# The set-up of a two-layer graph network shared out anew over the engines, its fills behind its stores, and the first loads of the message stage issued in it

**Profiler page.** How to read it: one execution, slowest core, us unless ns; L and a number is a source line. 1 busy time by engine, 2 the same in 40 slices (tenths; PEclk the granted TensorE clock), 3 DMA queues, 4 the chain that set the end, 5 groups by cost and what they waited for, 6 DMA issues and landing times. The chain is left out here.

```text
span 4094.3 us, 57203 instructions
## 1 busy us (share of the span) xinstructions
PE 2191.7 (54%) x18002; PEld 1401.3 (34%) x18002; DVE 2561.7 (63%) x4987; ACT 1001.6 (24%) x2288; POOL 2325.2 (57%) x2177
## 2 busy tenths in 40 slices
PE   3444454445544554454454455455547846665887
PEld 2222122222222222222222222333326745554776
DVE  6555565555555555455455455555447769998888
ACT  3111111111111111111111111111114766663101
POOL 1666565656666565554454545455452348886876
PEclk8767777767677777777677776777667557777999
DMA  8333334222222232222232222333216559998998
GB/s 216 112 99 99 99 102 119 76 68 80 77 69 75 79 92 88 90 87 90 88 97 86 90 91 90 98 100 101 92 47 214 169 179 359 355 362 340 400 406 335
DMA packets 261217, 605.84 MB, mean 148 GB/s; under 512 B 112848, under 2 KB 130128, under 8 KB 248376
## 3 DMA queue, kind: packets, MB, share of 16 engines
q1 hardware_dynamic: 186330, 385.45, 29.8%
q0 software_dynamic: 67488, 210.15, 13.8%
q10 hardware_dynamic: 7205, 7.74, 0.7%
HBM read 403.92 MB, written 199.25 MB: 147 GB/s over the span
## 5 line engine op out<-in xcount | busy, mean ns | idle before, releaser
L1332 POOL DMA_INDIRECT region_rows<-x_space,pos x1664 | 1648.6, 991 | 1345.4 <-DVE x_space L1237 835.2
L1128 PE MATMUL ps_cnt<-ident,work 128*128 128x128 f32 x832 | 187.6, 367 | 1028.3 <-DVE work L1228 856.3
L1035 ACT CAST x_space<-ps_cnt 128x512 bf16<-128x512 f32 x208 | 121.7, 585 | 2281.5 <-PE ps_cnt L1128 1155.3
L1128 PEld LDWEIGHTS ps_cnt<-ident,work 128*128 128x128 f32 x832 | 123.1, 185 | 1238.6 <-issue 1238.6
L1121 PE MATMUL ps_fx<-work,w_wf 128*128 128x512 f32 x416 | 299.6, 804 | 401.9 <-ACT work L1026 329.9
L1208 DVE TENSOR_REDUCE run<-ps_rank 128x98 f32<-128x392 f32 x208 | 116.7, 561 | 615.7 <-issue 611.2
L1233 DVE TENSOR_TENSOR work<-ps_cnt,x_space 128x512 f32<-128x512 f32 x208 | 143.9, 692 | 461.3 <-ACT x_space L1035 377.2
L1217 DVE TENSOR_REDUCE rank<-work 128x8 f32<-128x784 f32 x208 | 323.7, 1556 | 21.8 <-DVE work L1213 0.5
L1114 PE MATMUL ps_fx<-work,x_space 128*64 128x512 bf16 x1248 | 262.0, 491 | 32.9 <-issue 31.9
L1091 PE MATMUL ps_th<-x_space,w_wf 128*128 128x512 f32 x416 | 271.0, 737 | 15.5 <-DMA x_space<-rbf 8.2
L1121 PEld LDWEIGHTS ps_fx<-work,w_wf 128*128 128x128 f32 x416 | 78.7, 233 | 533.0 <-ACT work L1026 366.7
(11 more groups left out here) (276 smaller groups left out, 5255.2 us busy)
## 6 DMA issues: line engine op xcount, KB each, us to landing
tmp_space<-key_rows SPq DMA_DIRECT2D x98, 576.0 KB
x_space<-rbf SPq DMA_DIRECT2D x104, 512.0 KB
tmp_space<-rel_rows SPq DMA_DIRECT2D x104, 512.0 KB
region_rows<-x_space,pos POOLq DMA_INDIRECT x1664
tmp_space<-region_rows SPq DMA_DIRECT2D x48, 441.0 KB, 4.0
tmp_space<-region_rows SPq DMA_DIRECT2D x25, 588.0 KB
region_rows<-x_space SPq DMA_DIRECT2D x12, 1176.0 KB
tmp_space<-region_rows SPq DMA_DIRECT2D x25, 539.0 KB, 4.5
```

The costliest lines, as they stand in the source:

```text
L1128: last = e.transpose(ps_cnt[:, t * P:(t + 1) * P], product[:, t * P:(t + 1) * P], ident[:, :])
L1332: e.indirect_dma_start(out=region_rows, out_offset=bass.IndirectOffsetOnAxis(ap=pos[j][:, t:t + 1], axis=0), in_=rows_f[j][:, t, :], in_of ...
```

**Timings so far.**

- time, median of 3 runs: 4102.08 us (4076.07 to 4122.6)
- profiled execution, its time: 4096.21 us
- its span, mean granted TensorE clock: 4094.3 us, 0.731
- busy: PE, DVE, ACT, POOL: 2191.7, 2561.7, 1001.6, 2325.2 us
- scatter (L1332), 1664 transfers: 94.8 to 3064.4 us
- GpSimd TENSOR_TENSOR, 128x576 f32 (L1908): mean 1,722 ns
- VectorE TENSOR_TENSOR, 128x512 f32 (L1233): mean 692 ns
- set-up, VectorE's last instruction: begins at 67.05 us

**Reference program.**

```python
def L0(x, i, j, rbf, Wf1, bf1, Wf2, bf2, Wl, bl, gamma, beta):
    Wxh = x @ Wl.T + bl
    h = silu(rbf @ Wf1.T + bf1)
    f_ij = h @ Wf2.T + bf2
    msg = f_ij * Wxh[j]
    agg = segment_sum(msg, i, num_segments=x.shape[0])
    y = x + agg
    mu, var = mean(y, -1), var(y, -1)
    return (y - mu) * rsqrt(var + 1e-05) * gamma + beta

def L1(x, edge_index, edge_weight, W1, b1, W2, b2):
    src, dst = edge_index
    agg = segment_sum(x[src] * edge_weight[:, None], dst, num_segments=x.shape[0])
    return relu((agg + x) @ W1 + b1) @ W2 + b2

x = layernorm(x + L0(x, src, dst, edge_attr_64, ...))      # i = src, j = dst
x = layernorm(x + L1(x, stack([src, dst]), edge_weight, ...))
```

**Modification.**

- Sync queue: `group_dst` and `src` come first; after the inputs it loads the edge features of the first pass; it stores the relative rows after three of the 13 table stores and loads the first pass's relative rows back after seven; the fills of zeros come behind all 13 stores, and behind the fills the four windows of the first pass. The sync queue's first pass in the message stage then skips its loads.
- ScalarE's queue: `wl` and `bl` and four tiles of `x` come first, the other weights behind; TensorE and VectorE wait for those two weights alone. ScalarE makes `iota_rep` amid the table steps.
- VectorE: the constants come before the table; the splits, group ends and relative rows are put between the table's steps. Its low part runs three steps behind, with four buffers in place of two.
- GpSimd: takes the subtraction of the high part in 8 of the 13 steps, two casts of the split of `src`, and one addition over 1,664 columns, which ScalarE had.
- The word buffers move to the other large space, so that the first pass's buffers are free during the set-up; a flag tile (`leaves`) is bf16 in place of f32.

```diff
+        message_sem = stage_sems(0)
+        ld, rl = ([message_sem(f"f_{k}_{u}") for u in range(S // BATCH)] for k in ("ld", "rl"))
+        nl = [message_sem(f"f_nl_{j}") for j in range(S)]
...
+        LOADED = 1
...
+        NEAR_RESTS = 5
+        UNDER = -(-width // (T * PARTS * D // 2))
...
+            def subtract_high(e, g):
+                e.wait_ge(w_hi, g + 1)
+                if g >= WR:
+                    e.wait_ge(w_lo, g - WR + 1)
+                return e.tensor_tensor(wxh_rest[g % WR], wxh_f[:, wxh_blocks(g), :], wxh[:, wxh_blocks(g), 0, :],
+                                       ALU.subtract)
...
+                    e.wait_ge(src_d, 1)
+                    e.tensor_copy(hi_s[:, :], shifted_s).then_inc(src_split, 1)
+                    e.wait_ge(src_d, 2)
+                    e.tensor_copy(lo_s[:, :], src_i).then_inc(src_split, 1)
+                    for g in range(NEAR_RESTS, GN):
+                        subtract_high(e, g).then_inc(w_r1_far, 1)
+                    e.wait_ge(src_split, 2)
+                    e.wait_ge(dst_split, 1)
+                    e.tensor_scalar(meta_b[:, :, 0], lo_s, 1.0, None, ALU.add).then_inc(s_rep, 1)
+                    e.wait_ge(s_rep, 1)
 
                 @block.sync
                 def _(e):
+                    e.dma_start(group_dst_i[:, :], group_dst.broadcast_to([P, 2 * NG])).then_inc(s_ends, 16)
+                    e.dma_start(src_i, src).then_inc(in_src, 16)
                     e.dma_start(dst_rows_i[0:GP, :], dst_rows).then_inc(s_rel, 16)
                     e.dma_start(firsts_i[0:GP, :], firsts).then_inc(s_rel, 16)
-                    e.dma_start(group_dst_i[:, :], group_dst.broadcast_to([P, 2 * NG])).then_inc(s_ends, 16)
-                    for t, a in ((src_i, src), (dst_i, dst), (next_i, dst_next), (ew_s, ew)):
-                        e.dma_start(t[:, :], a).then_inc(s_in, 16)
+                    e.dma_start(dst_i, dst).then_inc(in_dst, 16)
+                    e.dma_start(next_i, dst_next).then_inc(in_next, 16)
+                    e.dma_start(ew_s, ew).then_inc(in_ew, 16)
+                    for u in range(S // BATCH):
+                        e.dma_start(found[S + u], rbf_batches[u, :, :]).then_inc(ld[u], 16)
+                    for g in range(GN):
+                        if g == UNDER:
+                            e.wait_ge(s_rel, 33)
+                            e.dma_start(rel_rows.rearrange("(q n) p -> q (n p)", n=GH * T), rel[0:GP, :]).then_inc(r_out, 16)
+                        if g == UNDER + 4:
+                            e.wait_ge(r_out, 16)
+                            e.wait_ge(w_under, 16 * UNDER)
+                            for u in range(S // BATCH):
+                                e.dma_start(rel_b[u], rel_batches[u:u + 1, :].broadcast_to([P, width])).then_inc(rl[u], 16)
+                        e.wait_ge(w_lo, g + 1)
+                        e.dma_start(part_rows[g * T * P:(g + 1) * T * P, :].rearrange("(b p) w -> p b w", p=P),
+                                    wxh[:, wxh_blocks(g), :, :].rearrange("p b c d -> p b (c d)")
+                                    ).then_inc(w_under if g < UNDER else w_parts, 16)
                     e.wait_ge(s_zero, 1)
...
-                    for g in range(GN):
-                        e.wait_ge(w_lo, g + 1)
-                        e.dma_start(part_rows[g * T * P:(g + 1) * T * P, :].rearrange("(b p) w -> p b w", p=P),
-                                    wxh[:, g * T:(g + 1) * T, :, :].rearrange("p b c d -> p b (c d)")).then_inc(w_parts, 16)
-                    e.wait_ge(w_parts, 16 * GN)
+                    e.wait_ge(s_base, 1)
+                    e.wait_ge(w_parts, 16 * (GN - UNDER))
+                    for j in range(S):
+                        node = e.value_load(base_i[0:1, j:j + 1], min_val=0, max_val=(NB - 1) * P)
+                        e.dma_start(near[j], part_rows[bass.ds(node, P), :]).then_inc(nl[j], 16)
...
-                    for k, a in w.items():
-                        e.dma_start(wts[k][:, :], a).then_inc(w_b, 16)
+                    for k in ("wl", "bl"):
+                        e.dma_start(wts[k][:, :], w[k]).then_inc(w_ab, 16)
+
                     def load(g):
                         if g >= WX:
                             e.wait_ge(w_f, g - WX + 1)
                         e.dma_start(x_by_feature[g % WX], x_t[g * P:(g + 1) * P, :]).then_inc(w_ld[g % WX], 16)
 
+                    for g in range(WX):
+                        load(g)
+                    others = [k for k in w if k not in ("wl", "bl")]
+                    for k in others:
+                        e.dma_start(wts[k][:, :], w[k]).then_inc(w_b, 16)
...
+                        if g < NEAR_RESTS:
+                            e.wait_ge(w_r1, g + 1)
+                        else:
+                            e.wait_ge(w_r1_far, g - NEAR_RESTS + 1)
+                        e.copy(wxh[:, wxh_blocks(g), 1, :], wxh_rest[g % WR]).then_inc(w_mid, 1)
...
                             load(g + WX)
                         if g:
                             middle_part(g - 1)
+                        if g == NEAR_RESTS - 1:
+                            e.wait_ge(s_iota, 1)
+                            e.copy(iota_rep[:, :, :], iota[:, 1:P + 1].unsqueeze(2).broadcast_to([P, P, RUN])).then_inc(s_meta, 1)
                     middle_part(GN - 1)
-                    e.wait_ge(s_keys, 1)
+                    e.wait_ge(in_ew, 16)
+                    e.wait_ge(src_split, 2)
+                    e.wait_ge(dst_split, 1)
                     e.copy(meta_f[:, :, 1], ew_s).then_inc(s_meta, 1)
-                    e.activation(meta_b[:, :, 0], lo_s, ACT.Identity, bias=1.0).then_inc(s_rep, 1)
-                    e.activation(meta_b[:, :, 1], lo_d, ACT.Identity, bias=1.0).then_inc(s_rep, 1)
-                    e.copy(iota_rep[:, :, :], iota[:, 1:P + 1].unsqueeze(2).broadcast_to([P, P, RUN])).then_inc(s_rep, 1)
-                    e.wait_ge(r_out, 16)
-                    e.wait_ge(s_rep, 3)
+                    e.activation(meta_b[:, :, 1], lo_d, ACT.Identity, bias=1.0).then_inc(s_meta, 1)
+                    e.wait_ge(w_b, 16 * len(others))
+                    e.wait_ge(s_meta, 3)
...
-                    e.wait_ge(w_b, 16 * len(w))
+                    e.wait_ge(w_ab, 32)
...
-                    products(0)
-                    products(1)
+                    for g in range(GN):
+                        products(g)
                     e.wait_ge(s_const, 5)
                     e.wait_ge(s_bad, 1)
                     e.matmul(ps_h[:, P:2 * P], ones_f[:, :], diag[:, :], start=True, stop=True).then_inc(s_sum, 1)
-                    for g in range(2, GN):
-                        products(g)
 
...
+                    step(e.tensor_copy(block_iota[:, :, :], iota[:, 0:NB].unsqueeze(2).broadcast_to([P, NB, T])))
+                    step(e.memset(onehot[1][:, :, :], 0.0))
+                    step(e.memset(ps_rank[:, NB * TQ:NB * (TQ + 1)], 0.0))
+                    step(e.tensor_scalar(node_1, node_iota[:, 0:1], 1.0, None, ALU.add))
+                    step(e.tensor_scalar(block_row, node_iota[:, 0:1], float(CAP), None, ALU.mult))
+                    step(e.tensor_scalar(extra_row, node_iota[:, 0:1], float(EXTRA), float(RUN), ALU.is_lt, ALU.mult))
+                    step(e.tensor_tensor(extra_row, extra_row, node_iota[:, 0:1], ALU.mult))
                     e.wait_ge(s_const, 5)
-                    e.tensor_scalar(diag[:, :], ident[:, :], bad, None, ALU.mult).then_inc(s_bad, 1)
...
+                    def ends_of_groups():
+                        e.wait_ge(s_ends, 16)
+                        first, spread = (t[:, :] for t in group_ends)
...
+                        step(e.tensor_scalar(first, first, float((NB - 1) * P), None, ALU.min))
+                        step(e.tensor_copy(base_i[:, :], first))
+                        e.sem_inc(s_base, 1)
+
+                    def relative_rows():
+                        e.wait_ge(s_rel, 32)
+                        step(e.tensor_scalar(firsts_f[0:GP, :], firsts_i[0:GP, :], float((NB - 1) * P), None, ALU.min))
+                        for h in range(GH):
...
+                        last.then_inc(s_rel, 1)
+
+                    def split_src():
+                        e.wait_ge(in_src, 16)
+                        e.tensor_scalar(shifted_s, src_i, 7, None, ALU.logical_shift_right).then_inc(src_d, 1)
+                        e.wait_ge(src_d, 1)
+                        e.tensor_scalar(src_i, src_i, P - 1, None, ALU.bitwise_and).then_inc(src_d, 1)
+
+                    def split_dst():
+                        e.wait_ge(in_dst, 16)
+                        step(e.tensor_scalar(shifted, dst_i[:, :], 7, None, ALU.logical_shift_right))
+                        step(e.tensor_copy(hi_d[:, :], shifted))
+                        step(e.tensor_scalar(shifted, dst_i[:, :], P - 1, None, ALU.bitwise_and))
```

(121 more changed lines are left out.)

38 lines of the change are left out of this document (11 added, 27 removed).

**Outcome.** New time over old: 1.0086, so slower.

| | before | after |
|---|---|---|
| time, median of 35 runs | 4091.53 us (4047.97 to 4122.6) | 4123.07 us (4083.96 to 4144.71) |
| ratio | | 1.0086, 95% interval 1.0066 to 1.0106 |
| span of the profiled execution | 4094.3 us | 4123.2 us |
| first scatter to last scatter | 94.8 to 3064.4: 2969.6 us | 97.4 to 3088.3: 2990.9 us |
| last scatter to the end of the span | 1029.9 us | 1034.9 us |

The change makes the kernel slower by 0.86%, some 35 us (31.5 us between the two medians). In the two traces 2.7 us of the 28.9 us lie ahead of the first scatter, 21.3 us between first and last scatter, where no line of the code was changed, and 5 us behind.

What follows compares the result with a forecast made beforehand. It took VectorE and, more, the transfers to bound the set-up, and a load the message stage's opening: 12 us plus 8 us gained, 4102 - 20 = 4082, stated as 4080 us given the profiled run and run scatter, range 4056 to 4106.

Steps and rivals of the forecast that it cites:

- nothing changes in the message stage: Message stage: paced by its scatters, unchanged, so an earlier first scatter moves the stage as a whole.
- the stage's pace: Message stage: paced by scatters; ScalarE waits 189.5 of 400 us for rows to land, which frees a buffer.
- The set-up's end: End of the set-up: at 55 us instead of 67.2 us, a gain of 12 us.
- VectorE's remaining work: Set-up: about 45 us of VectorE work from about 8 us on, so the end could come near 52 to 55 us.
- bytes over the rate of the first 25 us: Set-up and first loads: some 17 MB, less about 1.5 MB, at 279 GB/s take 55 us.
- two small weights: Start of the set-up: the table starts when two weights are there; VectorE's remaining work runs from about 8 us on.
- GpSimd's subtractions alone: Set-up: GpSimd's eight high-part subtractions take about 1.6 us each and keep up.
- The opening of the stage: Start of the message stage: loads already landed save the 8.87 us wait for relative rows, counted as 8 us.
- The rival named in the prediction: Fills and window loads collide as the message stage starts and GpSimd slows VectorE: gain lost, 4110 us; no separate chance given.
- Its other half: Set-up: GpSimd slows VectorE, part of the 4110 us rival; no separate size or chance given.

**Why the prediction was wrong.**

It forecast 4080 us, a gain of 20 us; the kernel took 4123.07 us, some 35 us more than before (ratio 1.0086, 1.0066 to 1.0106).

**Main cause: GpSimd's work in the set-up reaches into the message stage.** The prediction said that nothing changes in the message stage, so that it would move as a whole with an earlier first scatter. This step failed: the stage from first to last scatter took 2990.9 us for 2969.6 before. With GpSimd's share given back to VectorE and ScalarE and all else of the change kept, the kernel was at 1.0005 of the kernel before (0.9969 to 1.0042), so the share is worth 1.0086 - 1.0005 = 0.8%, about 33 us, give or take some 17 us by the two intervals. In the two profiled executions 4.4 us lie ahead of the first scatter (97.4 us with it, 93.0 without) and 24.8 us between first and last scatter (2990.9 and 2966.1 us). The kernel before with eleven idle one-column operations on GpSimd (two copies, eight subtractions, one addition; 2.6 us in all) was slower by 1.3% (1.0070 to 1.0189) with its first scatter in place at 94.8 us, and with eleven memsets instead it was not (0.9989, 0.9936 to 1.0041). Every kernel in which GpSimd had run such operations in the set-up has a scatter transfer of 952 to 956 ns at the least and 958 to 962 ns in the median; the others 963 to 967 and 969 to 972 ns. This mark tells the two groups apart in all of the ten profiles, five and five. The scatter's line in the changed kernel, and in the one with GpSimd's share given back (duration ns min/median/max, first and last start us):

```profile
L1418 POOL DMA_INDIRECT region_rows<-x_space,pos x1664: 952/958/1744, 97.4 to 3088.3; - x185
```

```profile
L1413 POOL DMA_INDIRECT region_rows<-x_space,pos x1664: 966/972/1741, 93.0 to 3059.1; - x185
```

How it makes the stage longer stays open. The traces show where the time goes. In three pairs of traces, each with and without such operations (the change and the change with GpSimd idle; the kernel before with eleven full-size operations and as it was; the one-column operations and the memsets), the transfers together took 27, 19 and 24 us less, and GpSimd's pauses of over 1 us between them 51, 67 and 66 us more, at nearly the same number of pauses (109 and 105, 108 and 112, 111 and 111). In these pauses GpSimd waits mostly for the rows that VectorE makes. Why they are longer is not shown.

The prediction also had the stage's pace wrong: it took ScalarE's waits, 189.5 of 400 us, for waits for rows to land, which frees a buffer. In all 14 of these cases ScalarE's wait for landed rows had ended at least 10 us earlier, and each ended within 0.03 us of TensorE's signal that the transposes were done.

What the traces show further is where the stage is bound, in both groups. GpSimd issues 16 transfers back to back, two groups of edges, and toward the end of that TensorE's completion signals stand still. In the kernel before, around 396 us (timeline):

```profile
392.62 1.09 PE L1128 MATMUL ps_cnt<-ident,work 128*128 128x128 f32 x4 [4.38 <-DVE work L1228]
...
395.60 1.50 PE L1114 MATMUL ps_fx<-work,x_space 128*64 128x512 bf16 x6
...
397.33 0.97 POOL L1332 DMA_INDIRECT region_rows<-x_space,pos  x1 [0.30 <-issue]
401.02 0.58 ACT L1035 CAST x_space<-ps_cnt 128x512 bf16<-128x512 f32 x1 [14.83 <-remote]
```

The transposes end at 393.7 us, yet ScalarE, which by then waits for them alone (its wait for landed rows was over at 384.92 us), starts at 401.02 us. The trace's semaphore records have TensorE's increments for the transposes at 401.00 us, for the counts at 401.08 us and for the windows at 401.16 us, though these are three pieces of work of 1.1 to 2.2 us each: the work was done and its signals came late, together. Such signals, over 3 us late, come 2.1 to 2.5 us behind the end of GpSimd's last transfer before them (median in each of the ten traces, 37 to 48 such holds in each). Two groups of edges then take 26.4 us. Now and then three groups are issued in a row, and the pace is better for that stretch. That a transfer 11 ns shorter, or what it is a sign of, makes such stretches rarer would fit, but the counts don't settle it: of the first 80 stretches 8, 10, 12, 13 and 14 had three groups or more in the five traces without such operations, and 1, 8, 8, 9 and 12 in the five with them. This is argued and not shown.

**The set-up's end.** The prediction put it at 55 us, 12 us earlier, from VectorE's remaining work (45 us, starting at 8 us) and from bytes over the rate of the first 25 us (279 GB/s). VectorE ended at 75.7 us, 8.5 us later than before. From its first table step at 18.2 us it was busy for 52.4 us. The bytes weren't the bar there: from 25 to 50 us the DMA engines were busy for 56% of the time and moved 156 GB/s. Three terms were missed:

1. The table didn't start when two small weights were there. Its first tile of `x` landed behind the input words at 16 us, and ScalarE, which makes the high parts, issued the other weights until 21.7 us. The prediction had the table run from about 8 us on.
2. GpSimd's addition over 1,664 strided columns took 7.02 us (3.90 us on ScalarE before) and the last table steps stood beside it:

```profile
56.21 10.56 SPq L516 DMA_DIRECT2D part_rows<-tmp_space  x6
...
57.53 0.68 DVE L616 TENSOR_TENSOR agg<-ps_fx,w_bl 128x512 f32<-128x512 f32 x1
58.13 8.21 DVE L621 TENSOR_TENSOR tmp_space<-work,tmp_space 128x512 bf16<-128x512 f32 x4
...
60.16 7.02 POOL L492 TENSOR_SCALAR edges_space<-edges_space 128x1664 bf16<-128x1664 bf16 x1
...
66.27 1.88 DVE L686 TENSOR_TENSOR x_space<-edges_space 128x1664 bf16<-128x1664 bf16 x1
```

   The four last low parts (the subtractions that make the third bf16 part of the table) took 8.21 us together, where one alone takes 0.68 us; one of them took 5.09 us. All 13 took 18.0 us, and 8.9 us with GpSimd idle. So the share did not even relieve VectorE: it was busy for 55.4 us in the set-up with it, 51.3 us with GpSimd idle and 51.6 us before. With GpSimd idle, although VectorE then had all 13 high-part subtractions, the last low part ended at 61.1 us in place of 66.3 us, and its set-up at 72.3 us in place of 75.7 us, still 5.1 us later than before (timeline of that kernel):

```profile
57.98 0.68 DVE L613 TENSOR_TENSOR tmp_space<-work,tmp_space 128x512 bf16<-128x512 f32 x1
...
59.19 1.88 DVE L613 TENSOR_TENSOR tmp_space<-work,tmp_space 128x512 bf16<-128x512 f32 x3
...
60.99 1.88 DVE L681 TENSOR_TENSOR x_space<-edges_space 128x1664 bf16<-128x1664 bf16 x1
...
70.37 1.95 DVE L699 SCALAR_TENSOR_TENSOR edges_space<-edges_space,scalars 128x1664 f32<-128x1664 bf16 x1
...
92.99 1.06 POOL L1413 DMA_INDIRECT region_rows<-x_space,pos  x1 [14.50 <-DVE x_space L1318]
```

   The prediction priced GpSimd's subtractions alone, at 1.6 us (1,722 ns for 576 columns are 1.53 us for 512; they took 1.16 to 1.52 us and did keep up), and took VectorE's own durations as fixed. The Trainium skill, GPSIMD Engine Reference, section Key points, says that GpSimd shares its SBUF interfaces with VectorE and contends with VectorE instructions in a 2-port mode or with two SBUF inputs. The low part has two SBUF inputs, and the trace agrees: 0.68 us alone, up to 5.09 us beside GpSimd. The very last low part took 0.68 us again, although the profile shows GpSimd's addition until 67.2 us.
3. Behind the last low part VectorE still has 9.4 us of further steps (66.3 to 75.7 us), which the change left at the end.

**The opening of the stage.** The prediction counted 8 us for loads already landed. VectorE's wait of 8.87 us for the relative rows went, a wait of 3.44 us for the seed rows (written by GpSimd's own transfers) came, and from VectorE's set-up to the first scatter 5.9 us were saved. The sign was right, the size a little high. The loads alone, added to the kernel before together with the moved word buffers, brought the first scatter 7.1 us forward and the kernel to 0.9955 (0.9925 to 0.9984): this part of the change is good. The new sharing alone, without it, is at 1.0113 (1.0068 to 1.0159).

**The rival named in the prediction** (fills and window loads collide) is not what happened: with the fills back in front the kernel stays at 1.0095 (1.0061 to 1.0129). Its other half, GpSimd slowing VectorE in the set-up, did happen and is the smaller part (4.4 us at the first scatter). That its 4110 us came nearer to the measured 4123 us is luck: the loss that it names is not the one that was found.

**What to carry to other kernels.**

Work given to an idle engine isn't free because that engine is idle: look at what its own later instructions cost after it, and at what its neighbour's instructions cost beside it. Here GpSimd's arithmetic took eight instructions of 0.69 us and two of 1.03 us off VectorE, whose busy time in the set-up still rose, and made the kernel about 33 us slower. When a change to a short stage moves a long one that it doesn't touch, compare the duration of a frequent instruction of the long stage in both profiles first (958 for 969 ns here), then put idle work of one kind into the old kernel; that separates causes that undoing parts of the change can't.

**What the runs showed of the hardware.**

- A few arithmetic or copy operations on GpSimd ahead of a long run of indirect transfers leave each transfer about 11 ns shorter (958 for 969 ns) and the kernel 0.8 to 1.3% slower, with the stage of 1,664 of them 25 to 49 us longer in pairs of traces; memsets don't. It lasts: each eighth of the stage's 3 ms has the same median.
- A GpSimd addition to a strided bf16 target (1,664 elements, 6.9 to 7.0 us) can hold a VectorE operation for most of its length: 0.7 us became 7.06 us, and 0.68 us became 5.09 us.
- TensorE's completion signals can come 3 to 10 us late while GpSimd issues indirect transfers back to back (16 in 20 us), and arrive together 2.1 to 2.5 us (median) after it stops.
- Issuing one transfer of 0.5 KB on ScalarE's queue took 4.01 us at the start of the kernel, in a stretch in which the DMA engines were busy for 91% of the time.
